# Last stage of an attention and feed-forward layer written out for all 16 blocks, with Wo two blocks ahead

## The chip, the core and the metric

The kernel runs on one core of a Trainium2 chip. Its engines work side by side and meet at semaphores: TensorE (PE; PEld is its weight load), VectorE (DVE), ScalarE (ACT), GpSimd (POOL), and SyncE (SP), which issues the DMAs. The metric is the device time of one execution in microseconds (us), the median of several runs.

## What is computed

One transformer layer with normalization after each part, for x of 4 x 2048 rows of 256 values: attention with 16 heads of 16 and ALiBi biases, then a low-rank feed-forward part. Cut to what matters here:

```python
scores = einsum('bqhd,bkhd->bhqk', Q, K) * scale + alibi
out = einsum('bhqk,bkhd->bqhd', softmax(scores), V).reshape(B, S, D)
x = layernorm(x + out @ Wo + bo)
h = gelu((x @ U1) @ V1 + b1)          # ranks 64 to 1024
x = layernorm(x + (h @ U2) @ V2 + b2) # 1024 to 64 to 256
```

## The kernel before

The program has three parts: projections to Q, K and V; attention, one head after the other (64 of them: 4 batches of 16); and the last stage, which does everything from the division by the softmax sums to the output. Attention holds nearly all of the time. The change touches its last head only where early pieces of the last stage are placed between its 16 steps, and then the last stage.

The last stage works on 16 blocks of 512 rows, four for each batch; in the code a block is `b, j`. For each block, with the engine and the names in it:

- SP loads the raw attention output (`raw`), the reciprocals of the softmax sums (`rcp`) and x (`x_sb`), in four buffers each.
- DVE multiplies `raw` by `rcp` (`divide`, L895). POOL adds bo to `x_sb` (`add_bo`, L934).
- PE multiplies by Wo into `rows_ps` (`project`, L872). DVE adds it to `x_sb` (L918).
- Normalization (`norm`): DVE takes statistics (`bn_stats`, L901) and aggregates them (`bn_aggr`, L905); POOL adds eps and raises to the power -0.5 (`rstd_of`, L926 and L929); DVE subtracts the mean and multiplies (L910) into `y_sb`. POOL adds b2 to y (`y_b2`, L942).
- PE transposes y (`turn`, L883), ACT copies it (`yT`, L891). PE multiplies by U1 (L1031), ACT copies to `low1` (L1076), PE multiplies by V1 in eight slices (L1042), ACT applies the GELU to each (L1081, shown as b_probs, whose room it uses), PE multiplies by U2 (L1050), ACT copies to `low2` (L1086), PE multiplies by V2 into `rows_ps` again (L1063).
- DVE adds that to `y_b2` (`res`, L1106) and normalizes a second time into `o_sb`; SP stores it.

`rows_ps` is a single buffer of PSUM: the Wo product of one block and the V2 product of another take turns in it, and each waits until DVE has read the other. `h_ps` has two buffers, so PE can be two slices of V1 ahead of the GELU; `yT` is turned into the first of them.

The order on each engine is written by hand in `period`, and `run_blocks` runs it: a loop over the first three batches with four blocks written out in it, then the last four blocks. In the period of block n, PE does U1(n), Wo(n+1), V1(n), U2(n), the turning of n+1 and V2(n). DVE does the whole first normalization of n+1, the division of n+2, then `res` and the whole second normalization of n. Because `norm` is one piece, DVE waits inside it for the power on POOL. The first normalization of block n+1 hangs on Wo(n+1), which PE does in the same period, and the turning of n+1 at the end of that period hangs on its y.

In the last head, `project` of block 0 stands behind step t = 9 and `turn` of block 0 behind t = 14. PE's steps there are score blocks (L535) and products with the values (L547), and ACT's exponentials (L624) consume them. DVE divides blocks 0 and 1 and normalizes block 0 in that time. A barrier of all engines stands between attention and the last stage. The reciprocals of the last batch's sums are taken by DVE at the start of the last stage (L1115).

Of the kernel before, what the change touches and what calls it, by code (L numbers as in the profile page):

```python
# [10 lines left out]
ALU = mybir.AluOpType  # L11
# [260 lines left out]
def attention(nc, ctx, pairs, rows, coarse, fine, ramps, alibi, v_rows, out_raw, identity_in):  # L272
# [53 lines left out]
    PROJECT_AT, TURN_BLOCK_AT = 9, 14  # L326
# [36 lines left out]
    def run(first_phase, next_phase):  # L363


        with nc.Block() as block:
# [129 lines left out]
            def _(pe):  # L496
# [238 lines left out]
def project_and_feed_forward(nc, ctx, pairs, x, out_raw, out_stored, recips, wo, bo, u1, v1, b1, u2, v2, b2, identity_in, out, h_room):  # L735
# [60 lines left out]
    stat_seen = sem("stat_seen")  # L796
# [15 lines left out]
    o_seen = sem("o_seen")  # L812
# [7 lines left out]
    FP = FB // 2  # L820

    def count(b, j, per=1, start=0):

        return b * (NB * per) + ((j + 1) * per + start)

    def parity_count(b, j, per):

        return b * (NB // 2 * per) + (j // 2 + 1) * per

    def loaded(b, j):  # L830

        return (b + (j // NB + 1)) * (16 * LOADS)

    def run_blocks(eng, period):

        with eng.Fori(0, B - 1) as b:
            for j in range(NB):
                period(b, j, 2)
        for j in range(NB):
            period(B - 1, j, NB - 1 - j)  # L840

    def load(sp, b, j):
        done = block_in[j]
        for c in range(KC):
            heads = out_raw[bass.ds(b * H + c * HH, HH), :, :]
            sp.dma_start(raw[j][:, c, :], heads[:, 32 * j:32 * j + HD, :]).then_inc(done, 16)
            sp.dma_start(rcp[j][:, c, :], recips[bass.ds(b * H + c * HH, HH), j:j + 1, :]
                         .to_broadcast([HH, HD, N])).then_inc(done, 16)
        sp.dma_start(x_sb[j][:, :, :], x[bass.ds(b, 1), j * N:(j + 1) * N, :]
                     .rearrange("a (t p) d -> p (a t) d", p=P)).then_inc(done, 16)  # L850
# [13 lines left out]
    def project(pe, b, j):  # L864

        pe.wait_ge(divided, count(b, j))
        for t in range(RT):
            if t % 2 == 0:

                pe.wait_ge(res_made, count(b, j - 2, 2, start=4) - (1 - t // 2))  # L870
            for c in range(KC):
                last = nc.tensor.matmul(rows_ps[:, t * D:(t + 1) * D], raw[j % NB][:, c, t * P:(t + 1) * P],  # L872
                                        wo_sb[:, c, :], start=(c == 0), stop=(c == KC - 1))
        last.then_inc(projected, 1)

    def turn(pe, b, j):

        pe.wait_ge(y_made, count(b, j))

        pe.wait_ge(gelu_done, count(b, j - 1, FB, start=4))  # L880
        for c in range(KC):
            for t in range(RT):
                last = nc.tensor.transpose(yT_ps[:, c, t * P:(t + 1) * P],  # L883
                                           y_sb[j % 2][:, t, c * P:(c + 1) * P], ident[:, :])
        last.then_inc(turned, 1)

    def copy_turned(act, b, j):
        act.wait_ge(turned, count(b, j))

        act.wait_ge(low1_made, count(b, j - 1, start=1))  # L890
        nc.scalar.activation(yT[:, :, :], yT_ps[:, :, :], ACT.Identity).then_inc(yT_copied, 1)  # L891

    def divide(dve, b, j):
        dve.wait_ge(block_in[j % NB], loaded(b, j))
        nc.vector.tensor_tensor(raw[j % NB][:, :, :], raw[j % NB][:, :, :], rcp[j % NB][:, :, :],  # L895
                                ALU.mult).then_inc(divided, 1)

    def norm(dve, which, src, dst, b, j, done):
# [3 lines left out]
        dve.wait_ge(stat_made[which], count(b, j, RT))  # L902
        dve.sem_inc(stat_seen, 1)
# [3 lines left out]
        dve.wait_ge(rstd_made[which], count(b, j))  # L907
        dve.wait_ge(var_made[which], count(b, j))
# [5 lines left out]
    def first_norm(dve, b, j):  # L914
        dve.wait_ge(bo_added, count(b, j))
        dve.wait_ge(projected, count(b, j))
        rows = x_sb[j % NB][:, :, :].rearrange("p t d -> p (t d)")
        nc.vector.tensor_tensor(rows, rows_ps[:, :], rows, ALU.add).then_inc(x_added, 1)  # L918
        dve.wait_ge(x_added, count(b, j, start=1))

        norm(dve, 0, x_sb[j % NB], y_sb[j % 2], b, j, y_made)

    def rstd_of(pool, which, b, j):

        pool.wait_ge(var_made[which], count(b, j))
        nc.gpsimd.tensor_tensor(var_eps[which][:, :], mean_var[which][:, :, 1], eps[:, :],  # L926
                                ALU.add).then_inc(eps_added[which], 1)
        pool.wait_ge(eps_added[which], count(b, j))
# [3 lines left out]
    def add_bo(pool, b, j):  # L932
        pool.wait_ge(block_in[j % NB], loaded(b, j))
        nc.gpsimd.tensor_tensor(x_sb[j % NB][:, :, :], x_sb[j % NB][:, :, :], bo_rows[:, :, :],  # L934
                                ALU.add).then_inc(bo_added, 1)

    def after_first_norm(pool, b, j):
        rstd_of(pool, 0, b, j)
        pool.wait_ge(y_made, count(b, j))
        if not (isinstance(b, int) and b == 0 and j < 2):  # L940
            pool.wait_ge(res_made, count(b, j - 2, 2, start=4))
        nc.gpsimd.tensor_tensor(y_b2[j % 2][:, :, :], y_sb[j % 2][:, :, :], b2_rows[:, :, :],  # L942
# [7 lines left out]
    def load_blocks(sp):  # L950
# [4 lines left out]
        for j in range(NB):  # L955
            load(sp, 0, j)

    def project_first(pe):
        pe.sem_inc(low1_made, 1)
        pe.sem_inc(h_made, FP)  # L960
        pe.sem_inc(gelu_done, 4)
        pe.sem_inc(low2_made, 1)
        pe.sem_inc(ffn_made, 2)
# [209 lines left out]
```

## Time and profile before

| | us |
|---|---|
| median of 3 runs | 2921.59 (2920.96 to 2923.09) |
| the profiled execution | 2921.09 |
| its span, from the first to the last instruction | 2919.2 |
| TensorE busy | 2838.9 (97%) |
| VectorE busy | 2604.6 (89%) |
| ScalarE busy | 2424.4 (83%) |
| GpSimd busy | 481.6 (16%) |

The shares are those of the whole program and mostly of attention. The last stage begins 2654.53 us into the span. A busy time is that of the union of an engine's instructions; an idle time is shown before the instruction that ended it, with the engine that released it.

### The profile page before, as it was taken

The numbers are of one execution on the slowest core, as the hardware profiler recorded it, in microseconds if no ns is written. First come the engines' busy times: TensorE is split into PE (matmuls) and PEld (weight loads), VectorE is DVE, ScalarE is ACT, GpSimd is POOL, SyncE is SP. The second block draws the span as 40 slices with busy tenths as digits, with TensorE's granted clock in tenths as the row PEclk, the third lists the DMA queues.
The fourth block names the chain that finished last, engine by engine and source line by source line (L and its number), as shares of the span: only waits on it lengthen the run. The fifth ranks groups of instructions, "written<-read, shape, count | busy, mean of one in ns | idle before, by whom it ended". The sixth has DMA issues, their size and how long they took to land. (4 is left out here: it accounts for less than half of the span.)

```text
span 2919.2 us, 65780 instructions
## 1 busy us (share of the span) xinstructions
PE 2838.9 (97%) x27008; PEld 1292.0 (44%) x27008; DVE 2604.6 (89%) x2644; ACT 2424.4 (83%) x4488; POOL 481.6 (16%) x494
## 2 busy tenths in 40 slices
PE   8989899999999999999999999999999999999987
PEld 5544344444444444444444444444444444445665
DVE  1359899999999999999999999999999999975776
ACT  2218899999999999999999999999999999995443
POOL 3000111111111111111111111111111111003543
PEclk9999999999999999999999999999999999999999
DMA  5656323333333333333333333333333333224441
GB/s 194 209 195 201 115 91 94 97 96 97 98 96 100 102 102 102 101 100 94 100 100 93 95 97 98 98 97 98 102 102 102 101 101 100 83 79 125 130 127 53
DMA packets 203568, 318.45 MB, mean 109 GB/s; under 512 B 24400, under 2 KB 135632, under 8 KB 194800
## 3 DMA queue, kind: packets, MB, share of 16 engines
q1 hardware_dynamic: 203280, 314.40, 34.8%
q8 instruction: 206, 3.38, 0.5%
q14 instruction: 82, 0.67, 0.1%
HBM read 203.69 MB, written 110.10 MB: 107 GB/s over the span
## 5 line engine op out<-in xcount | busy, mean ns | idle before, releaser
L659 DVE TENSOR_REDUCE b_chunk_max<-pair 128x1 f32<-128x1024 f32 x2048 | 2372.8, 1220 | 85.2 <-PE pair L508 82.3
L624 ACT ACTIVATE b_probs<-pair 128x512 f32<-128x512 f32 x4096 | 2214.9, 595 | 182.1 <-PE pair L535 66.6
L535 PE MATMUL pair<-b_q,b_k 54*128 54x512 f32 x4096 | 1288.0, 540 | 21.9 <-ACT b_probs L624 14.8
L547 PE MATMUL pair<-b_probs,b_v 128*32 128x256 f32 x16384 | 1297.3, 391 | 0.0
L508 PE MATMUL pair<-b_k,b_q 54*128 54x512 bf16 x4096 | 796.9, 387 | 12.0 <-DVE b_chunk_max L659 11.1
L535 PEld LDWEIGHTS pair<-b_q,b_k 54*128 54x128 f32 x4096 | 658.4, 190 | 81.5 <-ACT b_probs L624 65.1
L508 PEld LDWEIGHTS pair<-b_k,b_q 54*128 54x128 bf16 x4096 | 195.0, 93 | 831.5 <-issue 814.9
L547 PEld LDWEIGHTS pair<-b_probs,b_v 128*32 128x32 f32 x16384 | 329.1, 108 | 510.0 <-issue 355.3
L709 POOL TENSOR_TENSOR b_neg_parts<-b_neg_max,b_zeros 128x16 fp32r<-128x16 f32 x64 | 14.2, 221 | 2149.6 <-DVE b_neg_max L653 2149.6
L1081 ACT ACTIVATE b_probs<-pair,c_b_col 128x512 f32<-128x512 f32 x128 | 77.4, 686 | 59.8 <-PE pair L1042 58.5
L245 DVE TENSOR_TENSOR a_v<-pair,a_bv_rows 128x256 f32<-128x256 f32 x64 | 24.1, 419 | 95.2 <-PE pair L203 82.5
L694 POOL TENSOR_TENSOR b_coarse<-b_row,b_zeros 128x512 bf16<-128x512 f32 x64 | 82.0, 1281 | 93.9 <-DMA fine_parts<-b_fine 53.7
L699 POOL TENSOR_TENSOR b_fine<-b_row,b_fine 128x512 fp32r<-128x512 f32 x64 | 81.6, 1276 | 0.0
L695 POOL TENSOR_TENSOR b_fine<-b_row,b_zeros 128x512 fp32r<-128x512 f32 x64 | 81.5, 1274 | 0.0
L1042 PE MATMUL pair<-c_low,c_v 64*128 64x256 f32 x512 | 68.3, 396 | 9.1 <-ACT b_probs L1081 8.3
L697 POOL TENSOR_TENSOR b_coarse<-b_row,b_coarse 128x512 bf16<-128x512 f32 x64 | 74.3, 1162 | 0.0
L910 DVE TENSOR_SCALAR c_o<-c_res,c_mean_var,c_rstd 128x256 f32<-128x256 f32 x64 | 50.5, 848 | 22.6 <-POOL c_rstd L929 22.6
L216 ACT COPY a_xT<-pair 128x512 f32<-128x512 f32 x16 | 9.3, 587 | 64.1 <-PE pair L182 64.1
L872 PE MATMUL pair<-c_wo,c_raw 128*128 128x256 f32 x256 | 59.5, 385 | 0.4 <-issue 0.4
L1042 PEld LDWEIGHTS pair<-c_low,c_v 64*128 64x128 f32 x512 | 45.4, 186 | 30.9 <-ACT b_probs L1081 21.5
L195 PE MATMUL pair<-a_xT,a_wq 128*128 128x512 f32 x128 | 58.5, 609 | 0.6 <-ACT a_full L230 0.6
L203 PE MATMUL pair<-a_wv,a_xT 128*128 128x256 f32 x256 | 59.1, 389 | 0.0
(54 smaller groups left out, 919.1 us busy)
## 6 DMA issues: line engine op xcount, KB each, us to landing
fine_parts<-b_fine SPq DMA_DIRECT2D x64, 512.0 KB, 14.0
b_k<-fine_parts SPq DMA_DIRECT2D x128, 256.0 KB
rows<-a_full SPq DMA_DIRECT2D x16, 1024.0 KB
b_row<-rows SPq DMA_DIRECT2D x64, 256.0 KB, 14.2
coarse_parts<-b_coarse SPq DMA_DIRECT2D x64, 256.0 KB, 10.8
v_rows<-a_v SPq DMA_DIRECT2D x4, 4096.0 KB, 26.3
b_q<-coarse_parts SPq DMA_DIRECT2D x128, 128.0 KB
b_k<-coarse_parts SPq DMA_DIRECT2D x128, 128.0 KB
```

Of the source, the lines that this page charges most:

```text
L508: last = nc.tensor.matmul(scores1[c % 2][:, i * N:(i + 1) * N], q1[par][a:a + R1, t * P:(t + 1) * P], k1[par][a:a + R1, keys + i * N:keys ...
L535: nc.tensor.matmul(scores2[slot % XB], exact(k2[par][a:a + R2, t * P:(t + 1) * P]), exact(q2[par][a:a + R2, j // 2 * N:(j // 2 + 1) * N]), ...
L547: last = nc.tensor.matmul(out_ps[32 * j:32 * j + VW, half * VH:(half + 1) * VH], v2[head % 2][:, t * VW:(t + 1) * VW], probs[:, t % PR, j ...
L624: nc.scalar.activation(probs[:, t % PR, j * N:(j + 1) * N], scores2[slot_of(head, b) % XB], ACT.Exp).then_inc(slot_read, 1)
L659: nc.vector.tensor_reduce(chunk_max[head % 2][:, c:c + 1], scores1[c % 2][:, :], AX.X, ALU.max).then_inc(chunk_read, 1)
L694: nc.gpsimd.tensor_tensor(coarse_sb[:, :, 0, :], whole, clear, ALU.add).then_inc(high_made, 1)
L695: nc.gpsimd.tensor_tensor(exact(fine_sb[:, :, 0, :]), whole, clear, ALU.add).then_inc(high_made, 1)
L697: nc.gpsimd.tensor_tensor(coarse_sb[:, :, 1, :], whole, coarse_sb[:, :, 0, :], ALU.subtract).then_inc(parts_made, 1)
L699: nc.gpsimd.tensor_tensor(exact(fine_sb[:, :, 1, :]), whole, fine_sb[:, :, 0, :], ALU.subtract).then_inc(parts_made, 1)
L872: last = nc.tensor.matmul(rows_ps[:, t * D:(t + 1) * D], raw[j % NB][:, c, t * P:(t + 1) * P], wo_sb[:, c, :], start=(c == 0), stop=(c == ...
L1042: last = nc.tensor.matmul(h_ps[f // 2 % 2][:, i, f % 2 * HN:(f % 2 + 1) * HN], v1_sb[part, f * P:(f + 1) * P], low1[part, :], start=True, ...
L1081: nc.scalar.activation(hT[:, f, :].rearrange("p (i n) -> p i n", i=2), h_ps[f // 2 % 2][:, :, f % 2 * HN:(f % 2 + 1) * HN], ACT.Gelu_apprx ...
```

## The change

The loop is gone: all blocks are numbered n = 0 to 15 and written out with constant waits. The Wo product goes two blocks ahead instead of one, in two halves of two row tiles each, one behind the U1 product and one between the fourth and the fifth slice of V1. `norm` is split into `take_stats` and `normalize`, and DVE does other work between them. POOL's order follows. The division goes three blocks ahead. The Wo products of blocks 0 and 1 now both stand in the last head, behind t = 7 and t = 10, and the first normalization of block 0 and the statistics of block 1 with them; the reciprocals of the last batch are taken in DVE's turn 1.

```diff
-    PROJECT_AT, TURN_BLOCK_AT = 9, 14
+    PROJECT_AT, TURN_BLOCK_AT = (7, 10), 14
...
-                        if head == BH - 1 and t == PROJECT_AT:
-                            next_phase["project"](pe)
+                        if head == BH - 1 and t in PROJECT_AT:
+                            next_phase["project"](pe, PROJECT_AT.index(t))
...
-    def project(pe, b, j):
-        pe.wait_ge(divided, count(b, j))
-        for t in range(RT):
-            if t % 2 == 0:
-                pe.wait_ge(res_made, count(b, j - 2, 2, start=4) - (1 - t // 2))
+    def project(pe, n, half):
+        if half == 0:
+            pe.wait_ge(divided, n + 1)
+        if n >= 3:
+            pe.wait_ge(res_made, 2 * (n - 3) + half + 1)
+        elif n > 0:
+            pe.wait_ge(x_added, n)
...
+        for t in (2 * half, 2 * half + 1):
...
-    def turn(pe, b, j):
-        pe.wait_ge(y_made, count(b, j))
-        pe.wait_ge(gelu_done, count(b, j - 1, FB, start=4))
+    def turn(pe, n):
+        pe.wait_ge(y_made, n + 1)
+        if n > 0:
+            pe.wait_ge(gelu_done, (n - 1) * FB + 6)
...
-    def norm(dve, which, src, dst, b, j, done):
+    def take_stats(dve, which, src, n):
         for t in range(RT):
             nc.vector.bn_stats(stats[which][:, t, :], src[:, t, :]).then_inc(stat_made[which], 1)
-        dve.wait_ge(stat_made[which], count(b, j, RT))
-        dve.sem_inc(stat_seen, 1)
+        dve.wait_ge(stat_made[which], (n + 1) * RT)
         for t in range(RT):
             last = nc.vector.bn_aggr(mean_var[which][:, t, :], stats[which][:, t, :])
         last.then_inc(var_made[which], 1)
-        dve.wait_ge(rstd_made[which], count(b, j))
-        dve.wait_ge(var_made[which], count(b, j))
+    def normalize(dve, which, src, dst, n, done):
+        dve.wait_ge(rstd_made[which], n + 1)
         for t in range(RT):
             last = nc.vector.tensor_scalar(dst[:, t, :], src[:, t, :], mean_var[which][:, t, 0:1],
                                            rstd[which][:, t:t + 1], ALU.subtract, ALU.mult)
         last.then_inc(done, 1)
-    def first_norm(dve, b, j):
-        dve.wait_ge(bo_added, count(b, j))
-        dve.wait_ge(projected, count(b, j))
-        rows = x_sb[j % NB][:, :, :].rearrange("p t d -> p (t d)")
+    def add_x(dve, n):
+        dve.wait_ge(bo_added, n + 1)
+        dve.wait_ge(projected, 2 * (n + 1))
+        rows = x_sb[n % NB][:, :, :].rearrange("p t d -> p (t d)")
         nc.vector.tensor_tensor(rows, rows_ps[:, :], rows, ALU.add).then_inc(x_added, 1)
-        dve.wait_ge(x_added, count(b, j, start=1))
-        norm(dve, 0, x_sb[j % NB], y_sb[j % 2], b, j, y_made)
-    def rstd_of(pool, which, b, j):
-        pool.wait_ge(var_made[which], count(b, j))
+        dve.wait_ge(x_added, n + 1)
+        take_stats(dve, 0, x_sb[n % NB], n)
+    def make_y(dve, n):
+        if n >= 2:
+            dve.wait_ge(b2_added, n - 1)
+            dve.wait_ge(turned, n - 1)
+        normalize(dve, 0, x_sb[n % NB], y_sb[n % 2], n, y_made)
+    def add_ffn(dve, n):
+        dve.wait_ge(b2_added, n + 1)
+        if n > 0:
+            dve.wait_ge(o_made, n)
+        for i, cols in enumerate((slice(0, N), slice(N, 2 * N))):
+            dve.wait_ge(ffn_made, 2 * n + i + 1)
+            nc.vector.tensor_tensor(res[:, :, :].rearrange("p t d -> p (t d)")[:, cols], rows_ps[:, cols],
...
+        dve.wait_ge(res_made, 2 * (n + 1))
+        take_stats(dve, 1, res, n)
+    def make_o(dve, n):
+        if n >= 2:
+            dve.wait_ge(stored[n % 2], 16 * (n // 2))
+        normalize(dve, 1, res, o_sb[n % 2], n, o_made)
...
-        divide(dve, 0, 0)
-        divide(dve, 0, 1)
-        first_norm(dve, 0, 0)
-    def finish_norm(pool):
+        dve.wait_ge(recip_made, 1)
+        for n in range(3):
+            divide(dve, n)
+        add_x(dve, 0)
+        make_y(dve, 0)
+        add_x(dve, 1)
+    def start_norms(pool):
         pool.wait_ge(constants_in, 16 * CONSTANTS)
         pool.wait_ge(const_set, 2)
-        add_bo(pool, 0, 0)
-        add_bo(pool, 0, 1)
-        after_first_norm(pool, 0, 0)
+        for n in range(2):
+            add_bo(pool, n)
+        rstd_of(pool, 0, 0)
+        add_bo(pool, 2)
+        add_b2(pool, 0)
+        rstd_of(pool, 0, 1)
...
+                for n in range(LAST + 1):
+                    if n + NB <= LAST:
+                        if n == NB:
+                            sp.wait_ge(recip_made, 2)
+                            sp.dma_start(recip_rows[EARLY:, :], last_recip[:, :]).then_inc(recip_stored, 16)
+                            sp.wait_ge(recip_stored, 32)
+                        sp.wait_ge(y_made, n + 1)
+                        load(sp, n + NB)
+                    if n > 0:
+                        store(n - 1)
...
-                run_blocks(pe, period)
+                for n in range(LAST + 1):
+                    lower(n)
+                    if n + 2 <= LAST:
+                        project(pe, n + 2, 0)
+                    pe.wait_ge(low1_copied, n + 1)
+                    for f in range(FB // 2):
+                        widen(n, f)
+                    if n + 2 <= LAST:
+                        project(pe, n + 2, 1)
+                    for f in range(FB // 2, FB):
+                        widen(n, f)
+                    narrow(n)
+                    if n + 1 <= LAST:
+                        turn(pe, n + 1)
+                    raise_rows(n)
...
-                        first_norm(dve, b, j + 1)
-                    else:
-                        dve.wait_ge(o_made, count(b, j - 1))
-                    if ahead >= 2:
-                        divide(dve, b, j + 2)
...
-                dve.wait_ge(sums_in, 32)
-                nc.vector.reciprocal(last_recip[:, :], last_sums[:, :]).then_inc(recip_made, 1)
-                run_blocks(dve, period)
+                for n in range(LAST + 2):
+                    if n > 0:
+                        add_ffn(dve, n - 1)
+                    if n + 1 <= LAST:
+                        make_y(dve, n + 1)
+                    if n > 0:
+                        make_o(dve, n - 1)
+                    if n + 2 <= LAST:
+                        add_x(dve, n + 2)
+                    if n + 3 <= LAST:
+                        divide(dve, n + 3)
+                    if n == 1:
+                        dve.wait_ge(sums_in, 32)
+                        nc.vector.reciprocal(last_recip[:, :], last_sums[:, :]).then_inc(recip_made, 1)
             @block.gpsimd
             def _(pool):
-                def period(b, j, ahead):
-                    if ahead >= 1:
-                        after_first_norm(pool, b, j + 1)
-                    rstd_of(pool, 1, b, j)
-                    if ahead >= 2:
-                        add_bo(pool, b, j + 2)
-                run_blocks(pool, period)
+                for n in range(LAST + 2):
+                    if n > 0:
+                        rstd_of(pool, 1, n - 1)
+                    if n + 1 <= LAST:
+                        add_b2(pool, n + 1)
+                    if n + 2 <= LAST:
+                        rstd_of(pool, 0, n + 2)
+                    if n + 3 <= LAST:
+                        add_bo(pool, n + 3)
```

On PE, one period of the last stage (L1031 and L1039 are U1, L872 and L858 Wo, L1042 and L1051 V1, L1050 and L1062 U2, L883 and L870 the turning, L1063 and L1074 V2), before:

```order
L1031 MATMUL pair<-c_yT,c_u 64x256 x4
L872 MATMUL pair<-c_wo,c_raw 128x256 x8
L1042 MATMUL pair<-c_low,c_v 128x256 x16
L1050 MATMUL pair<-b_probs,c_u 64x256 x16
L883 MATMUL pair<-c_ident,c_y 128x128 x8
L1063 MATMUL pair<-c_v,c_low 128x256 x4
```

and now:

```order
L1039 MATMUL pair<-c_yT,c_u 64x256 x4
L858 MATMUL pair<-c_wo,c_raw 128x256 x4
L1051 MATMUL pair<-c_low,c_v 128x256 x8
L858 MATMUL pair<-c_wo,c_raw 128x256 x4
L1051 MATMUL pair<-c_low,c_v 128x256 x8
L1062 MATMUL pair<-b_probs,c_u 64x256 x16
L870 MATMUL pair<-c_ident,c_y 128x128 x8
L1074 MATMUL pair<-c_v,c_low 128x256 x4
```

The Wo product, whole and of block n+1 before, is now that of block n+2 and split around the first half of V1.

On DVE, one turn of the last stage from the addition of x on (c_x and c_y belong to the first normalization, c_res and c_o to the second, c_raw is the division), before:

```order
L918 TENSOR_TENSOR c_x<-pair,c_x 128x1024
L901 BN_STATS c_stats<-c_x 128x6 x4
L905 BN_AGGR c_mean_var<-c_stats 128x2 x4
L910 TENSOR_SCALAR c_y<-c_x,c_mean_var,c_rstd 128x256 x4
L895 TENSOR_TENSOR c_raw<-c_raw,c_rcp 128x1024
L1106 TENSOR_TENSOR c_res<-pair,c_y_b 128x512 x2
L901 BN_STATS c_stats<-c_res 128x6 x4
L905 BN_AGGR c_mean_var<-c_stats 128x2 x4
L910 TENSOR_SCALAR c_o<-c_res,c_mean_var,c_rstd 128x256 x4
```

and now, from c_res on:

```order
L925 TENSOR_TENSOR c_res<-pair,c_y_b 128x512 x2
L889 BN_STATS c_stats<-c_res 128x6 x4
L892 BN_AGGR c_mean_var<-c_stats 128x2 x4
L899 TENSOR_SCALAR c_y<-c_x,c_mean_var,c_rstd 128x256 x4
L899 TENSOR_SCALAR c_o<-c_res,c_mean_var,c_rstd 128x256 x4
L907 TENSOR_TENSOR c_x<-pair,c_x 128x1024
L889 BN_STATS c_stats<-c_x 128x6 x4
L892 BN_AGGR c_mean_var<-c_stats 128x2 x4
L883 TENSOR_TENSOR c_raw<-c_raw,c_rcp 128x1024
```

Neither y nor o stands directly behind the aggregation that its power needs: y takes the statistics of the turn before, and stands between those of res and o.

On DVE in the last head, from the divisions on, before:

```order
L895 TENSOR_TENSOR c_raw<-c_raw,c_rcp 128x1024 x2
L918 TENSOR_TENSOR c_x<-pair,c_x 128x1024
L901 BN_STATS c_stats<-c_x 128x6 x4
L905 BN_AGGR c_mean_var<-c_stats 128x2 x4
L910 TENSOR_SCALAR c_y<-c_x,c_mean_var,c_rstd 128x256 x4
```

and now:

```order
L883 TENSOR_TENSOR c_raw<-c_raw,c_rcp 128x1024 x3
L907 TENSOR_TENSOR c_x<-pair,c_x 128x1024
L889 BN_STATS c_stats<-c_x 128x6 x4
L892 BN_AGGR c_mean_var<-c_stats 128x2 x4
L899 TENSOR_SCALAR c_y<-c_x,c_mean_var,c_rstd 128x256 x4
L907 TENSOR_TENSOR c_x<-pair,c_x 128x1024
L889 BN_STATS c_stats<-c_x 128x6 x4
L892 BN_AGGR c_mean_var<-c_stats 128x2 x4
```

A third division stands ahead of the addition of x of block 0, and the addition and statistics of block 1 have come in behind its y.

## Rows read from the trace of the kernel before

**Rows 1.** Windows, last stage: us, busy per engine (instructions), granted clock, DMA share, GB/s

```profile
2654.53:2897.86 243.33, 220.39 (x1561) 150.62 (x1561) 174.72 (x406) 107.17 (x171) 114.86 (x87) 1.00 0.38 110
```

**Rows 2.** Chain that ended last, part of one period: start, us, engine, line

```profile
2876.88 1.03 POOL c_rstd L929
2877.93 1.39 DVE c_y L910 x4
2879.37 1.09 PE pair L883 x8
```

**Rows 3.** Timeline of PE, one period: start, us, instruction, count [idle before, releaser]

```profile
2865.30 1.08 PE L1031 MATMUL pair<-c_yT,c_u 128*64 128x256 f32 x8
2866.31 3.72 PE L872 MATMUL pair<-c_wo,c_raw 128*128 128x256 f32 x16
2869.96 2.00 PE L1042 MATMUL pair<-c_low,c_v 64*128 64x256 f32 x16
2872.52 2.29 PE L1042 MATMUL pair<-c_low,c_v 64*128 64x256 f32 x16 [0.56 <-ACT b_probs L1081]
2874.74 3.67 PE L1050 MATMUL pair<-b_probs,c_u 128*64 128x256 f32 x32
2879.37 1.09 PE L883 MATMUL pair<-c_ident,c_y 128*128 128x128 f32 x8 [0.95 <-DVE c_y L910]
2880.39 1.13 PE L1063 MATMUL pair<-c_v,c_low 64*128 64x256 f32 x8
2881.58 1.08 PE L1031 MATMUL pair<-c_yT,c_u 128*64 128x256 f32 x8
```

**Rows 4.** Timeline of PE, the last block, which has no Wo product

```profile
2897.86 1.08 PE L1031 MATMUL pair<-c_yT,c_u 128*64 128x256 f32 x8
...
2904.20 3.67 PE L1050 MATMUL pair<-b_probs,c_u 128*64 128x256 f32 x32
```

**Rows 5.** Timeline of DVE, one period, and the last block's o

```profile
2873.34 1.21 DVE L918 TENSOR_TENSOR c_x<-pair,c_x 128x1024 f32<-128x1024 f32 x1
...
2877.93 1.38 DVE L910 TENSOR_SCALAR c_y<-c_x,c_mean_var,c_rstd 128x256 f32<-128x256 f32 x4 [1.41 <-POOL c_rstd L929]
2879.22 1.22 DVE L895 TENSOR_TENSOR c_raw<-c_raw,c_rcp 128x1024 f32<-128x1024 f32 x1
2881.63 1.29 DVE L1106 TENSOR_TENSOR c_res<-pair,c_y_b 128x512 f32<-128x512 f32 x2 [1.18 <-PE pair L1063]
...
2886.29 3.41 DVE L910 TENSOR_SCALAR c_o<-c_res,c_mean_var,c_rstd 128x256 f32<-128x256 f32 x4 [1.41 <-POOL c_rstd L929]
...
2902.57 1.38 DVE L910 TENSOR_SCALAR c_o<-c_res,c_mean_var,c_rstd 128x256 f32<-128x256 f32 x4 [1.41 <-POOL c_rstd L929]
```

**Rows 6.** Timeline of POOL in the same stretch: the b2 and bo additions

```profile
2879.39 3.27 POOL L942 TENSOR_TENSOR c_y_b<-c_y,c_b_rows 128x1024 f32<-128x1024 f32 x1 [1.50 <-DVE c_y L910]
...
2886.23 2.35 POOL L934 TENSOR_TENSOR c_x<-c_x,c_bo_rows 128x1024 f32<-128x1024 f32 x1
...
2895.67 2.36 POOL L942 TENSOR_TENSOR c_y_b<-c_y,c_b_rows 128x1024 f32<-128x1024 f32 x1 [1.50 <-DVE c_y L910]
```

**Rows 7.** Timelines of PE, then of DVE, in the last head and the opening

```profile
2632.87 3.69 PE L872 MATMUL pair<-c_wo,c_raw 128*128 128x256 f32 x16 [0.36 <-issue]
2636.49 0.64 PE L547 MATMUL pair<-b_probs,b_v 128*32 128x256 f32 x8
...
2638.67 0.64 PE L547 MATMUL pair<-b_probs,b_v 128*32 128x256 f32 x8
...
2654.53 1.08 PE L1031 MATMUL pair<-c_yT,c_u 128*64 128x256 f32 x8 [1.83 <-PEq L366]
...
2623.54 1.22 DVE L895 TENSOR_TENSOR c_raw<-c_raw,c_rcp 128x1024 f32<-128x1024 f32 x1 [14.50 <-DMA c_x<-L_attn_x]
2630.49 1.23 DVE L895 TENSOR_TENSOR c_raw<-c_raw,c_rcp 128x1024 f32<-128x1024 f32 x1 [5.73 <-DMA c_x<-L_attn_x]
...
2658.12 3.35 DVE L1115 RECIPROCAL c_last_recip<-c_last_sums 64x512 f32<-64x512 f32 x1 [15.45 <-DMA c_last_sums<-out_raw]
```

More of the change, by code:

```diff
@@ L811, in project_and_feed_forward @@
     res_made = sem("res_made")
-    o_seen = sem("o_seen")
     o_made = sem("o_made")
@@ L820, in project_and_feed_forward, with load, loaded @@
     FP = FB // 2
[L822 to L842, printed above, removed]
+    LAST = B * NB - 1
+    halves = [(i, slice(i * RANK, (i + 1) * RANK), slice(i * HN, (i + 1) * HN)) for i in range(2)]
+    def load(sp, n):
+        b, j = divmod(n, NB)
         done = block_in[j]
         for c in range(KC):
[L845 to L850, printed above, removed]
+            heads = slice(b * H + c * HH, b * H + (c + 1) * HH)
+            sp.dma_start(raw[j][:, c, :], out_raw[heads, 32 * j:32 * j + HD, :]).then_inc(done, 16)
+            sp.dma_start(rcp[j][:, c, :], recips[heads, j:j + 1, :].to_broadcast([HH, HD, N])).then_inc(done, 16)
+        sp.dma_start(x_sb[j][:, :, :], x[b, j * N:(j + 1) * N, :].rearrange("(t p) d -> p t d", p=P)).then_inc(done, 16)
+    def loaded(n):
+        return (n // NB + 1) * (16 * LOADS)
     def load_constants(sp):
@@ L935, in add_bo, with add_b2 @@
                                 ALU.add).then_inc(bo_added, 1)
[L937 to L942, printed above, removed]
+    def add_b2(pool, n):
+        pool.wait_ge(y_made, n + 1)
+        if n >= 2:
+            pool.wait_ge(res_made, 2 * (n - 1))
+        nc.gpsimd.tensor_tensor(y_b2[n % 2][:, :, :], y_sb[n % 2][:, :, :], b2_rows[:, :, :],
@@ L999, in _, with store @@
             def _(sp):
+                def store(n):
+                    b, j = divmod(n, NB)
+                    sp.wait_ge(o_made, n + 1)
+                    sp.dma_start(out[b, j * N:(j + 1) * N, :].rearrange("(t p) d -> p t d", p=P),
+                                 o_sb[n % 2][:, :, :]).then_inc(stored[n % 2], 16)
                 for par in range(2):
@@ L1067, in period @@
                             last.then_inc(ffn_made, 1)
[L1069 removed]
+                for n in range(LAST + 1):
[13 more added lines that the diff above has]
+                    raise_rows(n)
             @block.scalar
             def _(act):
[L1073 to L1078 removed]
+                act.wait_ge(constants_in, 16 * CONSTANTS)
+                for n in range(LAST + 1):
+                    act.wait_ge(low1_made, n + 1)
+                    if n > 0:
+                        act.wait_ge(h_made, n * FP)
+                    nc.scalar.copy(low1[:, :], low1_ps[:, 0:HN]).then_inc(low1_copied, 1)
+                    if n > 0:
+                        act.wait_ge(low2_made, n)
                     for f in range(FB):
[L1080 removed]
+                        if f % 2 == 0:
+                            act.wait_ge(h_made, n * FP + f // 2 + 1)
                         nc.scalar.activation(hT[:, f, :].rearrange("p (i n) -> p i n", i=2),
```

154 lines of the change are left out of this document (60 added, 94 removed).

## Prediction, made before the change was run

> **What bounds the kernel now.** I read the engine shares first, then the last stage alone, then its chain of waits, then each engine's order of time. Attention is untouched until its last head, so only the end of the program matters: from the first product with U1 (2654.53) [rows 7] to that of the last block (2897.86) [rows 4] lie 15 periods in 243.33 us, 16.22 each. TensorE's granted clock is 1.00 there, the upper level of 2.4 GHz; TensorE is busy 220.39 us of it, VectorE 174.72, ScalarE 107.17, GpSimd 114.86, and DMA has a share of 0.38 [rows 1]. No engine is full, so a chain sets the pace: GpSimd's power, VectorE's y, TensorE's turning of y [rows 2]. VectorE stands still 1.41 us for each power, twice a block [rows 5], and TensorE stands still 0.95 us for y and 0.56 us for the GELUs [rows 3].
>
> How long would TensorE take for a period if it waited for nothing? From one U1 product to the next are 2881.58 - 2865.30 = 16.28 us [rows 3]. Off come 0.95 (y), 0.56 (GELU), and 0.29, by which the second half of the V1 product (2.29) is longer than the first (2.00), since it stops for the GELUs inside. That leaves 14.48 us.
>
> **The change, part by part.** *TensorE's period.* The turning of block n+1 no longer waits for y: the new order makes y(n+1) at the start of VectorE's turn n, some 8 us ahead, out of a variance of the turn before. The 0.95 goes. The GELU wait goes too: half of Wo (3.72 / 2 = 1.86 us) now stands between the halves of V1, more than 0.56 + 0.29 = 0.85. The first half of Wo still covers the copy of low1. What is late next is TensorE itself. The wait after raising (copy of yT) costs nothing: the turning starts 2.21 us before the next U1 product (2881.58 - 2879.37) and turning and raising fill that themselves (1.09 + 1.13) [rows 3]. So a period is 14.48 us if the others keep up.
>
> *Does VectorE keep up?* Its turn is now res, statistics, y, o, add x, statistics, divide. From res to the end of its aggregation: 2886.29 - 1.41 - 2881.63 = 3.25; y 1.38; add x to the end of its aggregation: 2877.93 - 1.41 - 2873.34 = 3.18; divide 1.22; o 1.38 when nothing disturbs it [rows 5]. That is 10.4 us. But GpSimd and VectorE shut each other out: o takes 3.41 instead of 1.38 when the bo addition (2.35) starts just ahead of it, and the b2 addition takes 3.27 beside a divide but 2.36 alone [rows 5, 6]. In the new order GpSimd does the power and then the b2 addition just where VectorE does y and o. If y keeps the power out, o starts 1.41 after it (the wait for a power) and is then held by the b2 addition: 3.25 + 1.38 + 1.41 + 3.41 + 3.18 + 1.22 = 13.8, less 0.1 of overlaps, 13.7 us. If they alternate the sum is 0.4 more, as power and b2 addition still cost VectorE once each. If o gets ahead of the b2 addition it is 2.0 less. All three are below 14.48, the usual one by 0.8, so TensorE sets the pace and these waits cost nothing; with a turn over 14.48 each further us is paid 14 times. I take 14.48.
>
> GpSimd's own queue: eps and power up to 1.41, twice, b2 2.36, bo 2.35, some 7.5 in a period. Counted from the start of a raising, res starts at 1.24 (2881.63 - 2880.39) and the divide ends 13.7 later, 0.5 into the next period; the power held by that divide and the bo addition then end at 0.5 + 1.41 + 2.35 = 4.2, and y wants to start at 1.24 + 3.25 = 4.5 [rows 3, 5]. That 0.3 is the tightest place, and the first rival stands there. SP now has, per block, the loads for block n+4 and then the store of n-1, with no register work; the loads follow y(n), two periods before their divide, and DMA has a share of 0.38 [rows 1], so no transfer ends on the path. Straight-line code for loops, and with it fewer table loads on ScalarE: nothing, as ScalarE is idle over half of the time; between -2 and +2 us in all, as attention, written out already, shows no cost.
>
> *Fewer Wo products in the stage.* Projection of blocks 0 and 1 now lies in the last head. Periods 0 to 13 have a Wo product: 14 x 14.48 = 202.7. Period 14 has none, and there the GELUs bound it: in the last block before the change the U2 product starts 2904.20 - 2897.86 = 6.34 after U1 [rows 4]; it takes 3.67, less 0.03 of overlap, turning 1.02 to the raising and 1.19 on to the next U1 [rows 3]: 12.2 us.
>
> *The opening.* One Wo product in attention holds the path up by 3.62 + 0.36 = 4.0 us (2632.87 to 2636.49, with 0.36 ahead) [rows 7]; moving that of block 0 from step 9 to step 7 changes nothing, as its divide ends at 2624.8 and step 7 at 2632.87 - 2 x 2.18 = 2628.5. The added one of block 1 costs another 4.0. It also waits for x of block 0, and ahead of that VectorE now divides block 2, which needs its load. The divides of blocks 0 and 1 started 2623.54 and 2630.49, when their loads landed, 6.95 apart [rows 7], so block 2's starts at 2637.44; 1.22 + 1.21 later, 2639.9, x is added. TensorE is there at 2628.5 + 3.62 + 3 x 2.18 + 0.36 = 2639.0. Stall: 0.9, between 0 and 3 if the load lands 2 us off. Behind this wait stand the steps of attention, and ScalarE's exponentials, so it counts in full. The first U1 product starts at 2654.53 + 4.9 = 2659.4.
>
> *The second reciprocal* (3.35) [rows 7] moves out of the opening, where it held block 1's x, to the end of VectorE's turn 1. The slack of 0.8 there takes part, leaving 2.6 us late; TensorE wants the first half of res (done at 1.24 + 0.65) for its Wo half at 2.20 (2882.59 - 2880.39) [rows 3], so 0.3 more is free: 2.3 us, once (0 to 3.3).
>
> *Sum.* 2659.4 + 202.7 + 2.3 + 12.2 = 2876.6 for the last U1 product. From there all is as before: 2919.2 - 2897.86 = 21.34. Span 2897.9; 1.9 us lie outside the span (2921.09 - 2919.2), so 2899.8 for such an execution, and the median of the runs is 0.5 over it: 2900.3 us, 21 below before.
>
> **The rivals.** *First: VectorE sets the pace at 15.5.* No row shows a large GpSimd addition beside the batch statistics. If those shut each other out as well, the bo addition, which now runs from about 1.9 to 4.2 us after a raising starts, holds the statistics of res from 2.5 (1.24 + 1.29) to 4.2: 1.7 us more, 13.7 + 1.7 = 15.4 to 15.5, and 14 x 1.0 = 14 us: 2914.5. For it: the pairs in rows 5 and 6. Against it: res itself runs in 1.29 us (2881.63) inside a b2 addition (2879.39 + 3.27) [rows 5, 6].
>
> Beside these rows, the Trainium skill (SBUF — State Buffer, section "SBUF: two separate sides") says that VectorE and GpSimd share one pair of ports, which one of them holds for a whole instruction while the other stands still, and that on VectorE's side only operations in a two-port mode or with two SBUF inputs want it. That rule speaks against this change where y, power, o and b2 addition now follow one another, and by it the turn is the same 13.7 us and the time 2900.3; the statistics, with one input, would stay out of it, and the first rival would fall away. The rows on o and the b2 addition agree (3.41 against 1.38, 3.27 against 2.36); for the statistics no row here shows it.
>
> *Second, slower than before: each GpSimd piece stops VectorE in full.* VectorE's 10.4 and GpSimd's 7.5 then follow one another, 17.9 us a period, and 14 x 3.4 = 48 us: about 2948. It decides from the point where 14 periods eat what the rest gives: 243.33 - 4.9 - 2.3 - 12.2 = 223.9, so 15.99 us a period. For it: both engines work on the same blocks at the same time now, where before one waited for the other. Against it: res beside the b2 addition, and that the eps and power pieces fall partly under a divide or a y.
>
> *Third: the opening and the reciprocal hide.* No stall at step 10 and none in turn 1, 0.9 + 2.3 less: 2897. Against it are the landings above.
>
> **How the numbers follow.** The forecast, TensorE-bound with 14.3 to 14.9 us a period and opening costs between 4 and 7, has a chance of 0.60 and spans 2896 to 2907; the first rival 0.21 (2907 to 2919); the second 0.06; the third 0.07; smaller mishaps 0.06. The range 2893 to 2915 holds the forecast, the third, and two thirds of the first rival. A difference below 0.2% (5.8 us) can't be told from no change; that is 2915.7 to 2927.4. Faster: 0.60 + 0.07 + 0.16 of the first rival + 0.04 = 0.87; same 0.07; slower 0.06.
>
> **What would show it.** Right: U1 products 14.5 us apart, no idle time before the turning of y, a GELU wait only in the last two blocks, y and o back to back on VectorE with o or y longer than 1.38, VectorE's only long idle time ahead of res, one Wo product at step 10 that starts near 2640, and one period some 2.3 us longer at block 2. Wrong: TensorE idle ahead of Wo for res in each period (VectorE bounds), statistics longer than 1.41 beside the bo addition (first rival), y and o several us long each and periods over 15.99 (second), or a Wo product at step 10 that starts after 2643.

## The result, and the profile after

The changed kernel takes 2903.75 us (median of 4 runs, 2902.25 to 2905.03), the kernel before in the same comparison 2921.28: a ratio of 0.994 (0.9924 to 0.9956), 17.5 us less. 2900.3 was forecast, with a range of 2893 to 2915. The execution profiled took 2905.03 us, with a span of 2903.2.

Cut into stages, the two spans differ as follows. Attention is measured up to the start of the first reciprocal (on VectorE, 2602.49 before and 2603.74 after), up to which the two kernels do the same work; the ends of the other stages are U1 products.

| stage | before, us | forecast, us | after, us |
|---|---|---|---|
| up to the first reciprocal | 2602.49 | 2602.49 | 2603.74 |
| opening: on to the first U1 | 52.04 | 56.9 | 62.27 |
| blocks: first U1 to last U1 | 243.33 | 217.2 | 216.01 |
| tail | 21.34 | 21.34 | 21.18 |

The blocks gave back 27.3 us, 1.2 more than forecast. The opening cost 10.2 instead of 4.9, and this execution's attention was 1.25 us longer.

TensorE in the changed kernel, its timeline of the opening, one period and the end (columns as in [rows 3]):

```profile
2629.67 3.72 PE L858 MATMUL pair<-c_wo,c_raw 128*128 128x256 f32 x16
...
2644.61 5.94 PE L858 MATMUL pair<-c_wo,c_raw 128*128 128x256 f32 x16 [4.67 <-DVE c_x L907]
...
2666.01 1.08 PE L1039 MATMUL pair<-c_yT,c_u 128*64 128x256 f32 x8 [1.47 <-PEq L366]
...
2724.70 1.08 PE L1039 MATMUL pair<-c_yT,c_u 128*64 128x256 f32 x8
2725.72 1.99 PE L858 MATMUL pair<-c_wo,c_raw 128*128 128x256 f32 x8
2727.64 2.00 PE L1051 MATMUL pair<-c_low,c_v 64*128 64x256 f32 x16
2729.57 1.99 PE L858 MATMUL pair<-c_wo,c_raw 128*128 128x256 f32 x8
2731.49 2.00 PE L1051 MATMUL pair<-c_low,c_v 64*128 64x256 f32 x16
2733.42 3.67 PE L1062 MATMUL pair<-b_probs,c_u 128*64 128x256 f32 x32
2737.03 1.09 PE L870 MATMUL pair<-c_ident,c_y 128*128 128x128 f32 x8
2738.05 1.13 PE L1074 MATMUL pair<-c_v,c_low 64*128 64x256 f32 x8
2739.22 1.08 PE L1039 MATMUL pair<-c_yT,c_u 128*64 128x256 f32 x8
...
2869.88 1.08 PE L1039 MATMUL pair<-c_yT,c_u 128*64 128x256 f32 x8
...
2874.00 2.29 PE L1051 MATMUL pair<-c_low,c_v 64*128 64x256 f32 x16 [0.56 <-ACT b_probs L1110]
...
2882.02 1.08 PE L1039 MATMUL pair<-c_yT,c_u 128*64 128x256 f32 x8
```

In the period nothing has a bracket: both waits of [rows 3] are gone, and from U1 to U1 are 14.52 us. Thirteen of the 14 periods with a Wo product are that long, and the other is 15.15 (the late reciprocal). The last one, without Wo, is 12.14, and the GELU wait of 0.56 stands there as forecast. Only the opening is off: the second Wo product waits 4.67 us, and then takes 5.94 where the first took 3.72.

VectorE's timeline has the other end of that wait, and a turn of the stage beside [rows 5]:

```profile
2642.10 1.23 DVE L883 TENSOR_TENSOR c_raw<-c_raw,c_rcp 128x1024 f32<-128x1024 f32 x1 [7.58 <-DMA c_x<-L_attn_x]
2643.24 1.22 DVE L907 TENSOR_TENSOR c_x<-pair,c_x 128x1024 f32<-128x1024 f32 x1
...
2739.31 1.29 DVE L925 TENSOR_TENSOR c_res<-pair,c_y_b 128x512 f32<-128x512 f32 x2 [2.34 <-PE pair L1074]
2740.64 1.41 DVE L889 BATCH_NORM_STATS2 c_stats<-c_res 128x6 f32<-128x256 f32 x4
2742.08 0.38 DVE L892 BATCH_NORM_AGGREGATE c_mean_var<-c_stats 128x2 f32<-128x6 f32 x4
2742.37 1.35 DVE L899 TENSOR_SCALAR c_y<-c_x,c_mean_var,c_rstd 128x256 f32<-128x256 f32 x4
2744.06 3.34 DVE L899 TENSOR_SCALAR c_o<-c_res,c_mean_var,c_rstd 128x256 f32<-128x256 f32 x4 [0.34 <-POOL c_rstd L943]
...
2750.30 1.19 DVE L883 TENSOR_TENSOR c_raw<-c_raw,c_rcp 128x1024 f32<-128x1024 f32 x1
```

The x of block 0 was added at 2643.24 because the division of block 2 stood ahead of it, and that waited 7.58 us for its load. In the turn VectorE works from 2739.31 to 2751.49, 12.18 us, and then waits 2.34 for TensorE; 13.7 was forecast. Most of the difference, 1.07 us, lies at o, which waits 0.34 for the power and not 1.41. GpSimd's timeline shows why:

```profile
2742.89 1.06 POOL L943 TENSOR_TENSOR c_rstd<-c_var_eps,c_minus_half 128x4 f32<-128x4 f32 x1
2743.93 2.35 POOL L955 TENSOR_TENSOR c_y_b<-c_y,c_b_rows 128x1024 f32<-128x1024 f32 x1
2750.47 1.09 POOL L940 TENSOR_TENSOR c_var_eps<-c_mean_var,c_eps 128x4 f32<-128x4 f32 x1 [4.18 <-DVE c_mean_var L892]
```

The power of o runs inside y (2742.37 to 2743.72), and neither is longer than alone: 1.06 and 1.35, against 1.03 [rows 2] and 1.38 [rows 5]. The b2 addition that follows holds o, 3.34 instead of 1.38, as forecast.

What made the Wo product of 5.94 us stands in the windows of the opening (us, busy of PE, PEld, DVE, ACT and POOL with instructions, granted clock, DMA share, GB/s):

```profile
2640.00:2642.00 2.00, 0.00 (x0) 0.00 (x0) 0.00 (x0) 0.87 (x2) 0.00 (x0) 1.00 0.66 194
2642.00:2644.00 2.00, 0.00 (x0) 0.00 (x0) 1.90 (x2) 0.00 (x0) 0.00 (x0) 0.59 0.67 215
2644.00:2646.00 2.00, 1.39 (x3) 1.18 (x4) 1.93 (x6) 0.00 (x0) 0.00 (x0) 0.50 0.52 156
2646.00:2648.00 2.00, 2.00 (x6) 1.62 (x5) 0.58 (x5) 0.00 (x0) 1.52 (x3) 0.50 0.52 152
...
2650.00:2652.00 2.00, 2.00 (x21) 0.65 (x19) 2.00 (x5) 0.41 (x1) 0.80 (x2) 1.00 0.03 11
```

After busy steps TensorE stands idle from 2639.94, and its granted clock falls to 0.50, which is the lower level of 1.2 GHz. The Wo product begins there and is 2.22 us longer for it; by 2650 the clock is back at 1.00.

### The profile page after: what moved, and what is told of

Same layout as the page of the kernel before. It is cut to its first block and busy times, and to the rows that moved or that the text cites. A ratio compares the mean times of both kernels' runs of the same rounds, so it can differ in the third digit from the quotient of the medians.

```text
span 2903.2 us, 65255 instructions
## 1 busy us (share of the span) xinstructions
PE 2838.7 (98%) x27008; PEld 1292.1 (45%) x27008; DVE 2603.7 (90%) x2644; ACT 2417.9 (83%) x4483; POOL 483.2 (17%) x494
## 5 line engine op out<-in xcount | busy, mean ns | idle before, releaser
L858 PE MATMUL pair<-c_wo,c_raw 128*128 128x256 f32 x256 | 65.5, 401 | 5.3 <-DVE c_x L907 4.7
L1051 PE MATMUL pair<-c_low,c_v 64*128 64x256 f32 x512 | 64.5, 390 | 2.1 <-ACT b_probs L1110 1.1
L1062 PE MATMUL pair<-b_probs,c_u 128*64 128x256 f32 x512 | 58.8, 382 | 0.0
L925 DVE TENSOR_TENSOR c_res<-pair,c_y_b 128x512 f32<-128x512 f32 x32 | 20.5, 683 | 42.2 <-PE pair L1074 42.2
```

Of the source, the lines that this page charges most:

```text
L858: last = nc.tensor.matmul(rows_ps[:, t * D:(t + 1) * D], raw[n % NB][:, c, t * P:(t + 1) * P], wo_sb[:, c, :], start=(c == 0), stop=(c == ...
L1051: last = nc.tensor.matmul(h_ps[f // 2 % 2][:, i, f % 2 * HN:(f % 2 + 1) * HN], v1_sb[part, f * P:(f + 1) * P], low1[part, :], start=True, ...
L1062: last = nc.tensor.matmul(low2_ps[part, 0:HN], u2_sb[:, f, :], hT[:, f, rows], start=(f == 0), stop=(f == FB - 1))
```

## The experiments

Theory: TensorE is the bound in the stage, by both the depth and the halves of Wo; in the opening, the division of block 2 ahead of the addition of x is what stops TensorE, and this stall also costs clock. All ratios are against the kernel before, run beside each kernel.

**The division of block 2 behind y of block 0.** It tells the cost of its place from that of the Wo product itself.

```diff
-        for n in range(3):
+        for n in range(2):
             divide(dve, n)
         add_x(dve, 0)
         make_y(dve, 0)
+        divide(dve, 2)
         add_x(dve, 1)
```

> The changed kernel with one line moved: in the last head VectorE divides block 2 behind y of block 0 instead of ahead of x of block 0. Theory (the opening lost 6.6 us against the forecast because TensorE stood 4.67 us at step 10 for the load of block 2, and then ran the Wo product at the lower clock, 5.94 instead of 3.7 us): the idle time ahead of that product falls below 0.5 us, the granted clock stays at 1.00, the product takes 3.7 us, and the time falls by 4.3 + 2.2 = 6.5 us to about 2897. Rival (a second Wo product in the last head costs this much wherever its operands are, since attention there is full): the clock or ScalarE's wait remains, and the time stays within 2 us of 2903.75.

Measured: 2895.88 us (2895.61 to 2896.82), ratio 0.9916 (0.9902 to 0.9929), 7.9 less than the changed kernel (6.3 less than in its repetition below). The second Wo product, on PE's timeline, has no wait and its usual length:

```profile
2637.43 3.72 PE L858 MATMUL pair<-c_wo,c_raw 128*128 128x256 f32 x16
```

and on VectorE's timeline the load still ends a wait, where nobody stands behind it:

```profile
2639.42 1.23 DVE L883 TENSOR_TENSOR c_raw<-c_raw,c_rcp 128x1024 f32<-128x1024 f32 x1 [1.26 <-DMA c_x<-L_attn_x]
```

The opening is 55.24 us, 7.0 less than in the changed kernel's profile (stall 4.67 and clock 2.22, 6.9), and all periods are as they were, 15.15 for the reciprocal included. So the division's place is the cause.

**The second Wo product two steps later.** The division stays ahead of x, and only TensorE's step moves.

```diff
-    PROJECT_AT, TURN_BLOCK_AT = (7, 10), 14
+    PROJECT_AT, TURN_BLOCK_AT = (7, 12), 14
```

> The changed kernel with the Wo product of block 1 behind step 12 instead of step 10, the order on VectorE untouched. Theory (the wait is for block 2's load, which ends at a time of its own): two steps of 2.18 us are filled in, so TensorE arrives at about 2644.2 and waits below 1 us, the clock stays up, and the time is about 2898. Rival (the product itself is the cost): 2903.75 within 2 us. If the load lands later than in the profile the two differ by what is left of the wait.

Measured: 2896.46 us (2895.62 to 2897.91), ratio 0.9917 (0.9903 to 0.993), the same as the first experiment within their spreads. On PE's timeline:

```profile
2643.13 3.72 PE L858 MATMUL pair<-c_wo,c_raw 128*128 128x256 f32 x16
```

No wait either, and an opening of 55.30. Two ways round the same wait give the same time, so it was the wait, not what VectorE does in it. Here the load landed early (34.7 us after the first reciprocal's start, 38.4 in the changed kernel's profile), so with this repair a late landing could still be felt; the five runs lie within 2.3 us.

**The changed kernel once more**, to see whether the landing moves from one execution to the next.

> The changed kernel itself once more. Theory (the landing of block 2's load differs from one execution to the next, 34.7 to 38.4 us behind the start of the first reciprocal in the profiles so far, and TensorE's wait at step 10 with it): the wait in this profile is anything from 1 to 5 us, the times spread over 3 us or more, and the median lies 5 to 8 us above that of the kernel with the divide of block 2 moved back (2895.9), at 2901 to 2904. Rival (the landing is the same in each execution and the forecast misread it): a wait of 4.5 to 5 us again and a spread below 1.5 us.

Measured: 2902.17 us, ratio 0.9933 (0.9919 to 0.9946), with five runs at 2898.9, 2899.0, 2902.17, 2902.32 and 2903.15. On PE's timeline:

```profile
2639.06 5.38 PE L858 MATMUL pair<-c_wo,c_raw 128*128 128x256 f32 x16 [1.46 <-DVE c_x L907]
```

The load landed 35.2 us after the first reciprocal's start, and the wait is 1.46 instead of 4.67; each of the 15 periods agrees with the first profile within 0.02. So the landing varies by some 3 us between these two profiles. The spread of the runs, 4.3, is not the landing alone: of the 6.1 us between the two spans (2903.2 and 2897.1) 3.8 lie in the opening (62.27 and 58.48) and 2.35 in attention. What the clock costs is not proportional to the wait: a third of it still leaves a Wo product 1.66 us too long.

**Both halves of Wo right behind U1**, two blocks ahead as in the change.

```diff
                     if n + 2 <= LAST:
                         project(pe, n + 2, 0)
+                        project(pe, n + 2, 1)
...
-                    if n + 2 <= LAST:
-                        project(pe, n + 2, 1)
```

> The changed kernel with both halves of the Wo product ahead of V1, so in one piece as before the change, still two blocks ahead. Theory (half of Wo between the halves of V1 hides a GELU wait of 0.56 + 0.29 us a period): the wait of 0.56 us ahead of the second half of V1 is back in each period, U1 products are 14.52 + 0.85 = 15.4 us apart, and 14 periods cost 12 us: about 2915.5. Rival (with TensorE freed of the other wait, the GELUs of ScalarE are far enough ahead anyway): 14.5 us, no change.

Measured: 2908.33 us (2906.09 to 2912.88), ratio 0.9959 (0.9944 to 0.9974). PE's timeline, from U1 to U1:

```profile
2706.23 1.08 PE L1039 MATMUL pair<-c_yT,c_u 128*64 128x256 f32 x8
...
2713.46 2.29 PE L1051 MATMUL pair<-c_low,c_v 64*128 64x256 f32 x16 [0.56 <-ACT b_probs L1109]
...
2721.48 1.08 PE L1039 MATMUL pair<-c_yT,c_u 128*64 128x256 f32 x8
```

The GELU wait is back to the digit, and the period is 15.25: the halves are worth 0.73 a block, against the 0.85 of the forecast (0.56 and 0.29). The rest is two small terms: two halves of Wo, 1.92 us each from start to start, are 0.19 longer than the whole (3.65 [rows 3]), and where no wait stands behind the first half of V1, the next step starts 0.07 before that has ended (1.93 from start to start, 2.00 to its end). The time is 7 below the expectation, of which the periods are 1.7 and the opening, taken over from the changed kernel's profile, 3.3: here it is 58.98, with a wait of 2.02.

**Wo one block ahead, still in halves, with the normalizations split.** Only the first Wo product stands in the last head then. POOL's order, the waits of `project` and of the raising, and the opening follow.

```diff
-                    if n + 2 <= LAST:
-                        project(pe, n + 2, 0)
+                    if n + 1 <= LAST:
+                        project(pe, n + 1, 0)
...
                     if n + 1 <= LAST:
-                        make_y(dve, n + 1)
+                        add_x(dve, n + 1)
                     if n > 0:
                         make_o(dve, n - 1)
-                    if n + 2 <= LAST:
-                        add_x(dve, n + 2)
-                    if n + 3 <= LAST:
-                        divide(dve, n + 3)
+                    if n + 1 <= LAST:
+                        make_y(dve, n + 1)
+                    if n + 2 <= LAST:
+                        divide(dve, n + 2)
```

> The changed kernel with Wo one block ahead again, in halves and with the normalizations split: VectorE does res(n-1), x(n+1), o(n-1), y(n+1), divide(n+2), GpSimd's order follows, and only block 0 has its Wo product in the last head. Theory by the timeline (the second half of Wo ends some 8 us after a raising starts, x and statistics take 3.0, o fills the wait for the power, y ends at 13.7 to 13.9, the turning wants it at 13.5): TensorE waits 0.3 to 0.4 us for y in a period, 14.9 us a period, 15 periods with Wo: 7 us more in the stage than the changed kernel, and 10.7 us less in the last head, so about 2900. Rival (the depth carries the whole 0.95 us of the wait for y, as the prediction had it): 15.5 us a period, 2909 or more.

Measured: 2907.78 us (2905.93 to 2909.05), ratio 0.9957 (0.9942 to 0.9972). The theory's number was missed and the rival's met more nearly. On PE's timeline:

```profile
2714.61 1.08 PE L1036 MATMUL pair<-c_yT,c_u 128*64 128x256 f32 x8
...
2727.71 1.09 PE L870 MATMUL pair<-c_ident,c_y 128*128 128x128 f32 x8 [0.72 <-DVE c_y L899]
...
2729.91 1.08 PE L1036 MATMUL pair<-c_yT,c_u 128*64 128x256 f32 x8
```

Of the 0.95 that TensorE waited for y before [rows 3], 0.72 are left, and the period is 15.30. With one block's lead the turning still hangs on work of its own period, so the depth is needed: 0.78 a block. The second reciprocal also costs more here, in one period of 17.08. The depth is paid with the second Wo product in attention, 3.6 us (openings of 55.24 and 51.62), in place of one in the stage.

**The depth without the split**: y and o made directly behind their own statistics again, each waiting for its power.

```diff
-                    if n + 1 <= LAST:
-                        make_y(dve, n + 1)
                     if n > 0:
                         make_o(dve, n - 1)
+                    else:
+                        make_y(dve, 1)
                     if n + 2 <= LAST:
                         add_x(dve, n + 2)
+                        make_y(dve, n + 2)
```

> The changed kernel with both normalizations whole again on VectorE (res, o, add x, y, divide; each waits for its power), Wo still two blocks ahead in halves, GpSimd's order as changed. Theory (the split is needed, since two waits of 1.41 and a bo addition that now starts just ahead of y and holds it 2 us push VectorE's turn over TensorE's 14.5): 3.1 + 1.4 + 3.3 + 3.0 + 1.4 + 3.4 + 1.2 = 16.8 us a period, about 2.3 x 14 = 32 us more, 2936 or so, slower than before the change. Rival (depth alone frees TensorE, the split is ornament): 14.5 to 14.8 us a period, within 5 us of the changed kernel.

Measured: 2936.58 us (2935.28 to 2938.13), ratio 1.0054 (1.0039 to 1.0069): slower than the kernel before. From block 3 on, periods alternate between 15.71 and 18.5, 17.1 on average. VectorE's timeline, and under it PE's:

```profile
2727.33 3.31 DVE L899 TENSOR_SCALAR c_y<-c_x,c_mean_var,c_rstd 128x256 f32<-128x256 f32 x4 [1.52 <-POOL c_rstd L943]
...
2736.31 3.35 DVE L899 TENSOR_SCALAR c_o<-c_res,c_mean_var,c_rstd 128x256 f32<-128x256 f32 x4 [1.49 <-POOL c_rstd L943]
```

```profile
2732.52 3.57 PE L858 MATMUL pair<-c_wo,c_raw 128*128 128x256 f32 x8 [2.27 <-DVE c_res L925]
```

Both waits for the power are back, and both y and o are held by a GpSimd addition. TensorE waits for res, and half a Wo product takes 3.57 instead of 1.99: the mean granted clock from 2700 to 2800 is 0.96. The average period is over the 15.99 from which the second rival decides, and the sign is the one it gives. Its mechanism carries only a part of it: of VectorE's turn 3.9 us are holds (3.31 + 3.35 - 2 x 1.38), and 3.0 are waits for the power, which belong to the order and not to the ports. GpSimd's order was left as changed, so that its bo addition starts right ahead of y and holds it, which it did not before the change (1.38 [rows 5]); an order of GpSimd made for whole normalizations was not tried, and might lose less.

**More work for VectorE**: the first experiment's order, and in every turn the statistics of res taken once more, 1.41 us, into a tile that nobody reads.

```diff
+        for i in range(1):
+            for t in range(RT):
+                nc.vector.bn_stats(spare[i][:, t, :], res[:, t, :])
         take_stats(dve, 1, res, n)
```

> The kernel with block 2 divided behind y of block 0, and in each turn four more batch statistics of res into a spare tile, 1.41 us more on VectorE that nothing uses. Theory (TensorE sets the pace; VectorE's turn is 12.2 us in the trace and has 2.3 us to spare): U1 products stay 14.52 us apart, and only the turn with the reciprocal lengthens, by up to 1.4 us: 2895.9 to 2897.5. Rival (VectorE and GpSimd are as tight as the prediction had them, 13.7 us): the turn comes to 15.1 and each period grows by 0.6, 8 us in all.

Measured: 2900.28 us (2899.11 to 2902.05), ratio 0.9929 (0.9914 to 0.9945): over the theory's 2897.5, and below the 8 us more of the rival. Yet PE's timeline has an unchanged period:

```profile
2732.44 1.08 PE L1044 MATMUL pair<-c_yT,c_u 128*64 128x256 f32 x8
...
2746.96 1.08 PE L1044 MATMUL pair<-c_yT,c_u 128*64 128x256 f32 x8
```

14.52 with 1.41 more on VectorE in each, whose wait ahead of res fell from 2.34 to 1.02 (timeline of VectorE; the extra statistics ahead of it):

```profile
2733.86 1.41 DVE L932 BATCH_NORM_STATS2 c_spare<-c_res 128x6 f32<-128x256 f32 x4
...
2747.05 1.29 DVE L926 TENSOR_TENSOR c_res<-pair,c_y_b 128x512 f32<-128x512 f32 x2 [1.02 <-PE pair L1079]
```

So TensorE is the bound. The time went where VectorE has no such slack: the period with the reciprocal is 16.45 (15.16 without the extra work), and the tail, where the last statistics lie on the path, is 22.54 (21.18). Of the 4.0 us between this profile's span and the first experiment's these are 2.65, and 1.24 is a longer attention. The expectation had the reciprocal's period (up to 1.4), but had left out the tail.

**Best version**: the first experiment, and the second reciprocal one turn earlier.

```diff
-                    if n == 1:
+                    if n == 0:
```

> The changed kernel with block 2 divided behind y of block 0, and the second reciprocal in VectorE's turn 0 instead of turn 1, where VectorE stands still 3.4 us ahead of the first res. Theory (the reciprocal cost 0.6 us in turn 1, since VectorE's turn has 2.3 us of slack and the reciprocal takes 3.3): the one long period (15.15 instead of 14.52) is gone, 0.6 us less than with the divide alone, about 2895.3. Rival (no difference): 2895.9.

Measured: 2895.59 us (2894.72 to 2896.33), ratio 0.9911 (0.9896 to 0.9926). On PE's timeline the period at block 2, which was 15.15, is now like any other:

```profile
2686.97 1.08 PE L1040 MATMUL pair<-c_yT,c_u 128*64 128x256 f32 x8
2701.49 1.08 PE L1040 MATMUL pair<-c_yT,c_u 128*64 128x256 f32 x8
```

The 0.63 shows in the trace alone; in the runs (0.3 less than the first experiment) it can't be told. Beside it the changed kernel's five runs began at 2898.9, above its highest, so this version is faster than both kernels.

## Why the prediction came out as it did

**TensorE's period: right.** 14.48 was worked out, 14.52 measured, with 1.41 us more on VectorE not changing it. Both waits went for the reasons given, as halves (0.73) and depth (0.78) show one by one. The sum left out two small terms that nearly cancel: the 0.19 by which the halves of Wo are longer, and 0.07 of overlap at each of the two places where a wait had stood. Period 14 (12.2 forecast, 12.14 measured) and the tail (21.34 and 21.18) followed.

**VectorE keeps up: right, by a wrong path.** The step had y and the power keep each other out, for 13.7 us, or 0.4 more if they alternate; the power ran beside y instead, and the turn is 12.18. That o is held by the b2 addition was right.

**The opening: the step that failed is its stall, "0.9, between 0 and 3".** It was 4.67 in one profile and 1.46 in another. The second Wo product began at 2644.61 in the first of them, later than the 2643 that the prediction gives as a sign that it is wrong, and at 2639.06 in the other. The landing of block 2's load had been extrapolated from a single execution (6.95 us from block to block), while here the steps are 8.05 and 8.80, and 6.93 and 7.32 in the repeated run. And the wait was priced as a wait alone: the lower clock behind it (2.22 and 1.66 us) is in no term. The other part, 4.0 for the Wo product, was nearly right at 3.6. In all the opening cost 10.2 us, and 6.4 in the repeated run's profile, against 4.9 in the sum.

**The second reciprocal: overpriced.** 2.3 was forecast and 0.63 measured, because VectorE waits 2.34 ahead of each res, not 0.8. The 1.7 us too many, less the 0.5 by which the 14 periods together are longer than forecast, hid a part of the opening's 5.3. That the time came within 3.5 us of the forecast is in part luck: two errors of opposite sign.

**The rivals.** The first falls. In a period of the changed kernel the two do not meet: VectorE's shorter turn lets the bo addition start early, and it ends at 2740.47, ahead of the statistics at 2740.64. Where they do meet, statistics beside a GpSimd addition of a whole block keep their 1.41. With Wo one block ahead, the statistics of res run wholly inside a bo addition (timelines of VectorE and of GpSimd):

```profile
2716.02 1.41 DVE L889 BATCH_NORM_STATS2 c_stats<-c_res 128x6 f32<-128x256 f32 x4
...
2715.66 2.35 POOL L948 TENSOR_TENSOR c_x<-c_x,c_bo_rows 128x1024 f32<-128x1024 f32 x1
```

That is what the rule in the Trainium skill (SBUF — State Buffer, section "SBUF: two separate sides") gives for an operation with one input and no two-port mode, and this trace agrees. The second falls for this order, and without the split it was half right. The third had its opening in the two repairs and its free reciprocal in the best version; together they reach 2895.6, a little below its 2897. Straight-line code shows no cost: in the stage, where it is new, TensorE has no idle time in the usual period, and up to the first reciprocal, where all kernels do the same, the profiles lie between 2600.21 and 2603.74 us, on both sides of the 2602.49 before.

## What to carry to other kernels

Put a step that waits for a transfer behind the steps that another engine is waiting for: one division moved by two lines gave 6 to 8 us, because TensorE stood behind it. Allow, beside a wait of TensorE, for the product that follows it at the lower clock (2 us here), and take a landing from several executions, not one. Before a normalization is put ahead by a block, split it around the engine that it waits for; the depth without the split, GpSimd's order left as it was, made this kernel slower.

## What the hardware showed that had not been expected

- The granted clock fell to 0.50 after waits of 1.46 and 4.67 us in the last head, behind busy steps (and of 1.89 in the kernel without the split), and the next Wo product took 5.38 and 5.94 us (and 5.38) instead of 3.72. The length of the wait alone does not decide it: the clock stayed at 1.00 after the 1.47 us ahead of the first U1 product, in both profiles, and, with more work on VectorE, after 1.89 us ahead of half a Wo product, which took its usual time on PE's timeline. What decides it, these runs leave open.

```profile
2689.93 1.97 PE L859 MATMUL pair<-c_wo,c_raw 128*128 128x256 f32 x8 [1.89 <-DVE c_res L926]
```

- GpSimd's power on 128x4 ran beside VectorE's y with neither delayed (1.06 and 1.35 us), while its addition on 128x1024 kept o, the same form of instruction, for 2 us. The Trainium skill (the same page and section) says that one side holds the shared ports for a whole instruction and the other stands still; for the addition the trace agrees, for the power it does not. The eps addition, also 128x4, was in turn held by a division to 1.09 us (2750.47, begun inside the division at 2750.30), against 0.20 to 0.28 elsewhere.
- The load of block 2, the same in each, let its division start 34.7, 35.2, 35.6, 35.7, 38.1, 38.4 and 38.9 us after the first reciprocal's start in the seven profiles where VectorE waited for it.
